# First transform of a graph kernel: count stored a row per step, x in halves, rectified rows in five slots

### Which function is being tuned?

```python
def _rel_graph_conv(h, src, dst, etypes, norm, basis, comp, bias, loop_w, apply_relu):
    hb = jnp.einsum('nd,bdo->bno', h, basis)          # 4 bases of 512 x 512
    coef = comp[etypes]
    m = coef[:, 0, None] * hb[0][src]
    for b in range(1, basis.shape[0]):
        m = m + coef[:, b, None] * hb[b][src]
    m = m * norm[:, None]
    agg = jax.ops.segment_sum(m, dst, num_segments=n)
    out = agg + bias + h @ loop_w
    return jax.nn.relu(out) if apply_relu else out

h = _rel_graph_conv(x, src, dst, edge_type_8, edge_weight, basis0, comp0, bias0, loop0, True)   # x: 1250 x 512
h = _rel_graph_conv(h, src, dst, edge_type_8, edge_weight, basis1, comp1, bias1, loop1, False)
...
```

### Which lines change?

The count is stored one group of rows a step, in ten steps, where it was two a step in five. x is loaded in two halves, asked for at steps 15 and 22 of SyncE's order where it was one load at step 10, and each half is turned ahead of the loop product of its half, ahead of steps 15 and 29. The rectified rows get five slots where there were two; even tiles are rectified by ACT and odd ones by DVE, and the turned tiles are moved by the other engine of the two. The first half's tiles are turned between the products of step 20, which is the first step of the second half, in three banks where there were two.

```diff
 class TransposeX:
+        self.later = at + 3 * KC + 2
...
+    def load(self, part):
+        C, sp = self.C, self.C.sp
+        if part == 0:
+            C.count_stored = C.count_store.stored.now()
+            sp.wait_ge(*C.count_stored)
+        rows = slice(part * HALF * P, (part + 1) * HALF * P)
+        sp.dma_start(self.x[:, part * HALF:(part + 1) * HALF, :],
+                     C.A["x"][rows, :].rearrange("(j p) d -> p j d", p=P)).then_inc(*self.x_in.inc())
...
 class Hidden:
+    def relued_tile(self, j):
+        return self.relued[j % 2](j // 2 + 1)
+
+    def moved_tile(self, j):
+        return (self.by_dve, self.by_act)[j % 2](j // 2 + 1)
...
     def on_sp(self, half):
         sp = self.C.sp
         for j in range(half * HALF, (half + 1) * HALF):
-            sp.wait_ge(*self.relued(j + 1))
-            sp.dma_start(tile_rows(self.rows, j), self.h[:, j % 2, :]).then_inc(*self.stored[j % 2].inc())
+            sp.wait_ge(*self.relued_tile(j))
+            sp.dma_start(tile_rows(self.rows, j), self.h[:, j % HALF, :]).then_inc(*self.stored[j % HALF].inc())
+
+    def turn(self, j):
+        C, pe = self.C, self.C.pe
+        pe.wait_ge(*self.relued_tile(j))
+        if j >= 3:
+            pe.wait_ge(*self.moved_tile(j - 3))
+        for k in range(KC):
+            ins = pe.transpose(C.bank[5 + j % 3][:, k * P:(k + 1) * P], self.h[:, j % HALF, k * P:(k + 1) * P],
+                               C.ident[:])
+        ins.then_inc(*self.turned.inc())
+
+    def beside_tile(self, j):
+        self.turn(j)
 
     def on_pe(self, half):
...
+        if half:
+            for j in range(HALF, NT):
+                self.turn(j)
...
+    def wait_for_slot(self, engine, j):
+        if j >= HALF:
+            engine.wait_ge(*self.stored[j % HALF](1))
+            engine.wait_ge(*self.turned(j - HALF + 1))
 
     def on_act(self, half):
         C, act = self.C, self.C.act
         act.wait_ge(*self.summed(half + 1))
...
+        for j in self.tiles(half, 0):
+            self.wait_for_slot(act, j)
+            act.activation(self.h[:, j % HALF, :], C.bank[j % HALF][:], ACT.Relu).then_inc(*self.relued[0].inc())
+        for j in self.tiles(half, 1):
+            act.wait_ge(*self.turned(j + 1))
+            act.copy(*self.moved(j)).then_inc(*self.by_act.inc())
...
     def on_dve(self, half):
...
+        dve.wait_ge(*self.summed(half + 1))
+        for j in self.tiles(half, 1):
+            self.wait_for_slot(dve, j)
+            dve.tensor_scalar(self.h[:, j % HALF, :], C.bank[j % HALF][:], 0.0, None,
+                              ALU.max).then_inc(*self.relued[1].inc())
+        for j in self.tiles(half, 0):
+            dve.wait_ge(*self.turned(j + 1))
+            dve.tensor_copy(*self.moved(j)).then_inc(*self.by_dve.inc())
...
 def transform(...), on_sp:
-            if extra and n == extra.at - 6:
-                extra.load()
-            if extra and 4 <= n < 4 + NT // 2:
-                for j in range(2 * (n - 4), 2 * (n - 4) + 2):
-                    C.count_store.row(j)
+            if extra and 4 <= n < 4 + NT:
+                C.count_store.row(n - 4)
+            if extra and n in (extra.at - 1, extra.later - 8):
+                extra.load(int(n >= extra.at))
...
 on_pe:
             if extra and n == extra.at - 1:
-                extra.on_pe()
+                extra.on_pe(0)
+            if extra and n == extra.later - 1:
+                extra.on_pe(1, [epilogue.moved_tile(j) for j in (HALF - 2, HALF - 1)])
...
-            ins.then_inc(*multiplied.inc())
+                if j == HALF - 1:
+                    ins.then_inc(*multiplied.inc())
+                if n == middle:
+                    epilogue.beside_tile(j)
...
 def layers_0_1:
-    h = M.new("h", [P, 2, D])
+    assert M.at <= M.end
+    M.at = tail - 4 * HALF * D
+    h = M.new("h", [P, HALF, D])
```

More of the change, by code:

```diff
@@ L1139, in __init__, with tiles, on_pe @@
         self.C, self.x, self.xT, self.at = C, x, xT, at
+        self.later = at + 3 * KC + 2
         self.x_in = C.landed("x_in")
         self.turned, self.by_act, self.by_dve = C.event("x_turned"), C.event("xT_act"), C.event("xT_dve")
[L1143 to L1149, removed]
+    def tiles(self, part):
+        return range(part * HALF, (part + 1) * HALF)
+    def load(self, part):
[6 more added lines that the diff above has]
+                     C.A["x"][rows, :].rearrange("(j p) d -> p j d", p=P)).then_inc(*self.x_in.inc())
+    def on_pe(self, part, free=()):
         C, pe = self.C, self.C.pe
-        pe.wait_ge(*self.x_in(1))
-        for j in range(NT):
+        pe.wait_ge(*self.x_in(part + 1))
+        for token in free:
+            pe.wait_ge(*token)
+        for j in self.tiles(part):
             if j >= 3:
@@ L1160, in moved, with on_act, on_dve @@
         return self.xT[:, :, j * P:(j + 1) * P], self.C.bank[5 + j % 3][:].rearrange("p (k n) -> p k n", k=KC)
-    def on_act(self):
+    def on_act(self, part):
         act = self.C.act
[L1164 to L1169, removed]
-        C, dve = self.C, self.C.dve
[L1171 to L1174, removed]
+        for j in self.tiles(part):
+            if j % 2 == 0:
+                act.wait_ge(*self.turned(j + 1))
+                act.copy(*self.moved(j)).then_inc(*self.by_act.inc())
+        act.wait_ge(*self.by_act(((part + 1) * HALF + 1) // 2))
+        act.wait_ge(*self.by_dve((part + 1) * HALF // 2))
+    def on_dve(self, part):
+        C, dve = self.C, self.C.dve
+        if part == 0:
+            dve.wait_ge(*C.count_stored)
+        for j in self.tiles(part):
+            if j % 2:
+                dve.wait_ge(*self.turned(j + 1))
+                dve.tensor_copy(*self.moved(j)).then_inc(*self.by_dve.inc())
 class Hidden:
@@ L1181, in __init__, with tiles @@
         self.C, self.h, self.hT, self.rows = C, h, hT, rows
-        self.relued, self.turned = C.event("relued"), C.event("tile_turned")
+        self.relued = C.event("relued"), C.event("hidden")
+        self.turned = C.event("tile_turned")
         self.by_act, self.by_dve = C.event("turned_by_act"), C.event("turned_by_dve")
-        self.stored = [C.landed(f"tile{s}_stored") for s in range(2)]
+        self.stored = [C.landed(f"tile{s}_stored") for s in range(HALF)]
     def done(self):
         return [self.by_act.now(), self.by_dve.now()]
+    def tiles(self, half, parity):
+        return [j for j in range(half * HALF, (half + 1) * HALF) if j % 2 == parity]
+    def relued_tile(self, j):
+        return self.relued[j % 2](j // 2 + 1)
+    def moved_tile(self, j):
+        return (self.by_dve, self.by_act)[j % 2](j // 2 + 1)
     def wait_for_bank(self, j):
-        self.C.pe.wait_ge(*self.relued(j + 1))
+        self.C.pe.wait_ge(*self.relued_tile(j))
     def on_sp_first(self):
@@ L1197, in on_sp @@
         for j in range(half * HALF, (half + 1) * HALF):
-            sp.wait_ge(*self.relued(j + 1))
-            sp.dma_start(tile_rows(self.rows, j), self.h[:, j % 2, :]).then_inc(*self.stored[j % 2].inc())
-    def on_pe(self, half):
[L1202 to L1210, removed]
-    def moved(self, j):
-        return self.hT[:, :, j * P:(j + 1) * P], self.C.bank[6 + j % 2][:].rearrange("p (k n) -> p k n", k=KC)
+            sp.wait_ge(*self.relued_tile(j))
[11 more added lines that the diff above has]
+        self.turn(j)
+    def on_pe(self, half):
+        if half:
+            for j in range(HALF, NT):
+                self.turn(j)
+    def moved(self, j):
+        return self.hT[:, :, j * P:(j + 1) * P], self.C.bank[5 + j % 3][:].rearrange("p (k n) -> p k n", k=KC)
+    def wait_for_slot(self, engine, j):
+        if j >= HALF:
+            engine.wait_ge(*self.stored[j % HALF](1))
+            engine.wait_ge(*self.turned(j - HALF + 1))
     def on_act(self, half):
@@ L1254, in wait_for_bank, with beside_tile @@
         self.C.pe.wait_ge(*self.added(j + 1))
+    def beside_tile(self, j):
+        pass
     def load(self, half):
@@ L1373, in on_act @@
         for n, (half, m, k) in enumerate(steps):
-            if extra and n == extra.at:
-                extra.on_act()
+            if extra and n in (extra.at, extra.later):
+                extra.on_act(int(n > extra.at))
             if n > middle:
@@ L1403, in on_dve @@
                 continue
-            if extra and n == extra.at:
-                extra.on_dve()
+            if extra and n in (extra.at, extra.later):
+                extra.on_dve(int(n > extra.at))
             if n > middle:
```

### What does the profiler show before the change?

One profiled execution on the slowest core, in us unless ns is written; L12 is line 12 of the kernel. 1 busy time (PEld: TensorE's weight loads), 2 busy tenths in 40 slices (PEclk: granted clock), 3 DMA queues, 4 the chain that ended last, 5 costly groups with the idle time before them and its releaser, 6 DMA issues.

```text
span 3165.1 us, 44246 instructions
## 1 busy us (share of the span) xinstructions
PE 2981.6 (94%) x14658; PEld 2180.8 (69%) x14658; DVE 2091.6 (66%) x5076; ACT 1277.5 (40%) x2250; POOL 1171.0 (37%) x938
## 2 busy tenths in 40 slices
PE   5898998999979989999999999999999999999999
PEld 2333675444743357875458998789987999779987
DVE  7999323887358863345367678667776776767777
ACT  5666432002340033342154455345542555435554
POOL 4666236665456643442103022511135101431022
PEclk9999998999989999999999999999999999999999
DMA  3555523665236642324003001210014001130012
GB/s 86 159 164 160 172 80 121 173 171 151 80 120 176 174 122 94 98 89 139 7 34 103 15 31 50 92 46 13 31 50 129 14 8 64 43 103 15 8 64 79
DMA packets 129586, 279.39 MB, mean 88 GB/s; under 512 B 22726, under 2 KB 45574, under 8 KB 128338
## 3 DMA queue, kind: packets, MB, share of 16 engines
q0 software_dynamic: 40320, 132.15, 14.7%
q1 hardware_dynamic: 87602, 141.76, 14.2%
q10 hardware_dynamic: 1440, 2.62, 0.2%
HBM read 227.85 MB, written 27.48 MB: 81 GB/s over the span
## 4 chain that ended last, share of the span: by engine, by line
PE 75%; DVE 10%; another core or an unknown queue 6%; DMA 3%; ACT 3%; issue 3%; POOL 1%; SPq 1%; DVEq 0%; POOLq 0%; ACTq 0%
PE bank L155 15%; PE bank L157 15%; PE bank L156 15%; PE bank L885 11%; PE bank L2481 5%; PE bank L2145 3%; PE bank L1785 2%; PE bank L860 2%; DVE y_tile L2097 1%; DVE y_tile L2099 1%; DVE x_stats L2080 1%; DMA yT_lo<-yT_new_lo 1%; PE bank L896 1%; PE bank L1053 1%
## 5 line engine op out<-in xcount | busy, mean ns | idle before, releaser
L885 PE MATMUL bank<-gathered,selector 128*128 x1328 | 649.8, 614 | 62.4 <-SPq L848 30.3
L987 DVE TENSOR_TENSOR G<-G,bank 128x512 f32 x664 | 456.0, 687 | 140.4 <-PE bank L885 118.3
L885 PEld LDWEIGHTS bank<-gathered,selector 128*128 128x128 f32 x1328 | 230.3, 193 | 327.7 <-issue 319.4
L2569 ACT CAST probT<-bank 128x512 fp32r<-128x512 f32 (+2 forms) x480 | 212.2, 515 | 262.8 <-PE bank L2481 262.0
L1453 POOL TENSOR_TENSOR weight_parts<-weight_ring,weight_parts 128x512 fp32r<-128x512 f32 x130 | 187.4, 1442 | 305.4 <-ACT weight_parts L1386 305.3
L1412 DVE TENSOR_TENSOR lhs_parts<-G,lhs_parts 128x640 fp32r<-128x640 f32 x122 | 102.4, 840 | 298.9 <-ACT lhs_parts L1384 298.7
L2651 DVE CUSTOM_DVE_ANT_0 prob<-bank,count_by_src 128x512 f32<-128x512 f32 (+1 forms) x480 | 258.3, 588 | 58.6 <-PE bank L157 58.6
L2577 DVE TENSOR_TENSOR probT<-bank,probT 128x512 fp32r<-128x512 f32 (+2 forms) x480 | 254.2, 585 | 52.1 <-ACT probT L2569 51.3
L870 ACT COPY G<-bank 128x512 f32<-128x512 f32 x160 | 82.3, 653 | 494.4 <-issue 252.0
L155 PE MATMUL bank<-weight_parts,lhs_parts 128*128 128x512 f32 x680 | 268.7, 395 | 12.8 <-POOL weight_parts L1453 7.9
L157 PE MATMUL bank<-weight_parts,lhs_parts 128*128 128x512 f32 x680 | 267.1, 393 | 0.0
(11 more groups left out here) (294 smaller groups left out, 6819.0 us busy)
## 6 DMA issues: line engine op xcount, KB each, us to landing
weight_ring<-in_L_gnn_basis SPq DMA_DIRECT2D x64, 256.0 KB, 2.7
weight_ring<-in_L_gnn_bases SPq DMA_DIRECT2D x64, 256.0 KB, 2.7
x_L<-x_rows SPq DMA_DIRECT2D x50, 256.0 KB, 4.4
x_rows<-x_L SPq DMA_DIRECT2D x50, 256.0 KB, 5.3
yT_hi<-yT_new_hi SPq DMA_DIRECT2D x4, 2560.0 KB, 11.0
yT_lo<-yT_new_lo SPq DMA_DIRECT2D x4, 2560.0 KB
count_rows<-count SPq DMA_DIRECT2D x10, 642.0 KB, 8.6
count_by_dst<-count_rows SPq DMA_DIRECT2D x10, 642.0 KB, 4.2
```

Of the source, the lines that this page charges most:

```text
L885: pe.matmul(bank[s % banks][:], sel[:, s % SELECTORS, :], xs[:, ds(slot[s % BATCH], 1), :].rearrange("p t d -> p (t d)"), start=True, stop ...
L987: dve.tensor_tensor(g, g, bank[s % banks][:], ALU.add).then_inc(*added.inc())
L2569: ins = act.copy(hi, of)
```

### What were the times without the change?

| | us |
|---|---|
| median of 3 executions (lowest, highest) | 3163.71 (3155.44, 3164.91) |
| the profiled execution, its span | 3166.57, 3165.1 |
| first matmul of the first transform, from the span's start | 347.73 |
| first gather of the next aggregation | 520.62 |

### Did it help?

Change in run time: -0.26%.

| | before | after |
|---|---|---|
| median of 20 executions (lowest, highest), us | 3162.35 (3155.44, 3167.53) | 3154.96 (3144.81, 3158.35) |
| the profiled execution, its span, us | 3166.57, 3165.1 | 3154.71, 3153.4 |
| first matmul of the first transform to the turning of x, us | 59.0 | 51.1 |
| turning of x to the next gather, us | 114.1 | 113.7 |
| first matmul to the next gather, us | 173.1 | 164.9 |

The ratio of after to before is 0.9974, with a 95% interval of 0.9968 to 0.9980: about 8.2 us less, and 6.3 to 10.1 by the interval. The stage times are differences of starts in the timelines of TensorE and POOL, each rounded by itself; the first matmul's record starts at 347.49 us before and at 348.93 us after, 0.24 us ahead of its piece in the chain of waits. The two profiled spans differ by 11.7 us, more than the medians do; the stage accounts for 8.3 us of that.

A forecast was written before the change was run, and what follows sets the result against it. While operands are ready TensorE bounds the first transform, at 0.23 us a matmul. Front 7.5, middle 3.2 and end 1 us sum to nearly 12 us off 3163.71: 3152.0 us, range 3144.0 to 3160.0.

The forecast's parts named there:

- main term: Front, first ten steps of the first transform: weights no longer wait behind count stores and x, 7.5 us off.
- the middle: First rectified tile to the second half's steps: five slots and two engines let the product start sooner, 3.2 us off.
- The 2 us of slow matmuls: Front: about 2 us of matmuls at the halved rate (0.43 us each) that follows the wait for weights go.
- 7.5 - 0.7 - 2.4 - 2.2 leaves 2.2 us: Middle: of the wait from 430.28 to 437.83 us before the second half's first matmul, 2.2 us are won.
- 1 us of slow matmuls: Middle: 1 us of slow matmuls is won besides the 2.2 us of waiting.
- The three terms taken off: Middle: 0.7 us until the product starts, 2.4 us for five turns, 2.2 us of late operands behind ACT's last move.
- turning x in two halves instead of at once changes nothing: First transform: the turns of x only split, so no change in time.
- rectifying, turning and storing the second half faster wins nothing by itself: End: the second epilogue shortens by about 5 us, but POOL's 17.60 us memset holds the next gather.
- The last 1 us of the forecast: End: perhaps 1 us is won, as the loop weights no longer load against the first gathers.

The follow-up runs named there:

- masked kernel: Kernel before with one more register instruction (waited count masked with 1023) ahead of each aggregation step on TensorE and each gather on POOL: 3180.66 us, ratio 1.0023.

### Why was the prediction right in its main term and too high in the middle?

The forecast was 3152.0 us, 11.7 us less; measured were 3154.96 us and 8.2 us less by the ratio. The time lies in the forecast range and on the forecast side, but the move is 0.26%, and the forecast gave a change within 0.3% a chance of 0.33 and a larger gain 0.63.

The main cause of the gain is the weights in the first ten steps of the first transform. The count was stored in pairs of rows through the queue that also loads the weights, and the chunks of weights landed behind these stores and behind x. The forecast gave 7.5 us for this, 5.5 of waiting and 2 of matmuls at half the clock behind the wait. In the traces the way from the first matmul to the turning of x fell from 59.0 to 51.1 us, 7.9 us. With only the stores spread and x asked for later it fell from 58.0 to 51.1 us, TensorE's waits for split weights from 6.2 to 0.2 us, and the whole time by 5.9 us.

The forecast laid the delay on SyncE's wait for the last store to land, with x and the weights sent only then, and did not separate the stores from x. With x asked for later, out of the way of the weights, but the stores still in pairs, the way took 56.0 us, and a chunk took 12.20 us to land behind the stores. So by one trace of each the burst of stores weighs 4.9 us and the place of x 2.0 us; the latter is within what the unchanged front varies by (58.0 to 60.8 us), and the whole times do not settle the shares. The 2 us of slow matmuls fitted by luck of the execution: behind the last wait the granted clock was 0.63 over 4.60 us in the trace of before, and 1.00 in the masked kernel with the same order of stores and x.

The Trainium skill (DMA: Bandwidth & Descriptors, "Queues, rings and completion order") states that each DMA engine takes the descriptors of one issuing engine's queue in ring order. The trace is in line with it: chunks of weights, which land in a median of 2.7 us over the whole kernel, took up to 12.20 us behind the stores on the same queue. It does not show that the order is the cause, since the DMA engines were also busy all the time there (a share of 1.08 from 370 to 380 us, where it is 0.85 with the stores spread).

The step that failed is the middle, between the first rectified tile of the first half and the steps of the second half. There the forecast booked 3.2 us: "7.5 - 0.7 - 2.4 - 2.2 leaves 2.2 us, and 1 us of slow matmuls". The three terms taken off were nearly right. The product started 0.74 us after the first rectified tile did, the five turns between the products took 0.44 us each, 2.2 us where 2.4 were forecast, and the next step stood idle for 2.73 us behind late operands, where 2.2 were forecast. From that tile to the next step's start the kernel took 9.4 us where it took 11.9, a win of 2.5 us. What was missed is that the slow matmuls did not go: they moved. Before, the stretch at 0.43 us a matmul covered turns that mostly waited and the first six matmuls of the product. After, it covered about eight matmuls of the next step, which took 5.1 us where a step takes 3.4, and gave back 1.7 us. With the old stores and the old x beside it, the new way to rectify and turn is worth 0.6 us between the turning of x and the gather (113.3 against 113.9 us), and its whole time cannot be told from that of its base.

That the late operands cost what the trace says was shown by a kernel that makes them ahead of ACT's and DVE's moves of the turned tiles: no idle time was left and the stage fell by 3.0 us, from 164.9 to 161.9 us. A slow stretch stayed, now in the product with the turns.

The forecast that turning x in two halves instead of at once changes nothing held: the turns and the wait behind them cost 5.0 us before, and 2.5 and 2.6 us for the halves after.

The forecast that rectifying, turning and storing the second half faster wins nothing by itself held. The last rows landed at 507.6 us and the next gather started at 513.78, because POOL's 17.60 us memset of G stood between. With half of that memset left out the gather started 6.1 us earlier and waited for the rows instead.

The last 1 us of the forecast, for loop weights that no longer load against the first gathers, is not shown. The first gather landed in 5.19 us in the trace of before and 3.38 us after, but in 3.46 us with the old epilogue and masked waits too, so it differs between executions with the same epilogue.

### What carries over to other kernels?

A burst of stores beside the loads of weights can hold up the matmuls, so spread it over the steps: here, with ten stores in pairs and x early, TensorE waited 6.2 us for split weights, and with the same stores one a step and x late 0.2 us. When work is threaded between products, put the operands of the next step ahead of the tail of that work in every engine's order, and do not book slow matmuls as saved, since here they appeared again in the next dense stretch. Before counting a shorter epilogue, look at what the next stage waits for besides it: here a memset on another engine.

### What did the runs show of the hardware?

The slow stretches of TensorE do not follow from the idle time just ahead of them alone. After 2.73 us of idle the changed kernel ran at half the clock. After 0.78 us of idle the changed kernel ran the product with the turns at the full clock, and the kernel that makes the operands ahead of the moves, with the same instructions on TensorE, ran it at 0.50 for 3.3 us. In the front of the kernel before, the granted clock fell to 0.63 after an idle of 2.67 us, and in the same place of the masked kernel it stayed full after 2.97 us; first the kernel before, then the masked one, in the windows view:

```profile
387.70:392.30 4.60, 4.53 (x13) 3.61 (x14) 0.61 (x1) 0.00 (x0) 1.75 (x1) 0.63 0.47 114
```

```profile
392.90:397.50 4.60, 4.60 (x20) 3.81 (x21) 0.65 (x2) 0.87 (x2) 1.69 (x1) 1.00 0.41 114
```

What decides it stays open. The Trainium skill (TensorE: Matmul & The Clock Gate, "What's actually happening") says that the window of the activity monitor is free-running and does not start anew with a kernel, and that the point of change therefore varies. These stretches would fit that, but no run here tests it.

In the middle of the changed kernel two weight splits of POOL took 3.69 us where two take 2.82, while DVE ran two subtractions of the left side in 2.62 us where two take 1.65. The Trainium skill (SBUF — State Buffer, "Who interferes with whom") states that a VectorE instruction with two inputs in SBUF contends with a GpSimd instruction that reads SBUF. The trace agrees: both engines were slower than in steps where the two hardly overlap, and the split that the next step waits for took 1.89 us where one takes 1.41, so by estimate about 0.5 us of the 2.73 us idle came from it.
